# The last adapter's finish in two parts, the last two tiles in step, their rows stored by two other queues

**Profiler page.** How to read it: one execution, slowest core, us unless ns; L and a number is a source line. 1 busy time by engine, 2 the same in 40 slices (tenths; PEclk the granted TensorE clock), 3 DMA queues, 4 the chain that set the end, 5 groups by cost and what they waited for, 6 DMA issues and landing times.

```text
span 219.3 us, 3238 instructions
## 1 busy us (share of the span) xinstructions
PE 185.2 (84%) x1101; PEld 160.0 (73%) x1101; DVE 122.0 (56%) x304; ACT 82.7 (38%) x174; POOL 71.5 (33%) x82
## 2 busy tenths in 40 slices
PE   0599967779986899999999999999998799897620
PEld 0588856769864688878888888899997798896410
DVE  5967672794598724996492520225455366536450
ACT  1352733443345903673244440055522344310400
POOL 8386281006245044563360400000133123114232
PEclk9999999999999999999999999999999999999995
DMA  3787389000996011040000000001034321040001
GB/s 98 232 246 202 105 244 245 33 0 4 276 278 199 17 32 64 0 161 34 0 0 0 3 0 0 0 0 51 6 93 145 95 67 54 25 144 24 24 3 48
DMA packets 18298, 17.84 MB, mean 81 GB/s; under 512 B 1953, under 2 KB 16618, under 8 KB 18282
## 3 DMA queue, kind: packets, MB, share of 16 engines
q1 hardware_dynamic: 17096, 14.98, 22.4%
q0 software_dynamic: 1120, 2.63, 4.3%
q10 hardware_dynamic: 66, 0.02, 0.0%
HBM read 16.58 MB, written 1.05 MB: 80 GB/s over the span
## 4 chain that ended last, share of the span: by engine, by line
PE 68%; DVE 13%; issue 6%; ACT 4%; DMA 3%; SPq 3%; POOL 1%; DVEq 0%; ACTq 0%; POOLq 0%
PE bank L603 16%; PE bank L605 15%; PE bank L604 15%; PE bank L721 5%; PE bank L707 5%; DVE g_l L1317 4%; PE bank L700 3%; DMA wuA<-in_L_cond_W_up 2%; PE bank L766 2%; PE bank L665 1%; DMA role_col_i<-in_itok_B 1%; PE bank L653 1%; PE bank L731 1%; SPq L560 1%; ACT g_h L964 1%
## 5 line engine op out<-in xcount | busy, mean ns | idle before, releaser
L1317 DVE TENSOR_TENSOR g_l<-g_full,g_h 128x512 fp32r<-128x512 f32 (+1 forms) x40 | 36.6, 924 | 31.0 <-ACT g_h L964 30.8
L961 ACT ACTIVATE g_full<-bank,vecs 128x512 f32<-128x512 f32 (+1 forms) x40 | 24.2, 604 | 47.9 <-PE bank L605 37.2
L1432 POOL TENSOR_TENSOR rstdA<-rstdA,power 128x1 f32<-128x1 f32 x16 | 9.4, 590 | 50.6 <-DVE rstdA L1181 50.5
L964 ACT ACTIVATE g_h<-bank,vecs 128x512 fp32r<-128x512 f32 (+1 forms) x40 | 23.9, 598 | 0.0
L1396 POOL TENSOR_TENSOR mw_l<-stage,mw_h 128x1024 fp32r<-128x1024 f32 x6 | 15.3, 2546 | 22.2 <-DVE mw_h L1175 22.2
L603 PE MATMUL bank<-ao_h,mw_h 128*128 128x256 f32 (+1 forms) x48 | 16.7, 348 | 0.0
L1396 POOL TENSOR_TENSOR cw_l<-stage,cw_h 128x1024 fp32r<-128x1024 f32 x4 | 10.8, 2714 | 17.6 <-DVE cw_h L1175 17.6
L603 PE MATMUL bank<-ao_h,cw_h 128*128 128x512 f32 x32 | 13.2, 413 | 3.7 <-ACT g_h L964 3.7
L603 PE MATMUL bank<-g_h,mw_h 128*128 128x256 f32 (+1 forms) x48 | 16.2, 338 | 0.0
L603 PE MATMUL bank<-cms_h,mw_h 128*128 128x256 f32 (+1 forms) x48 | 15.3, 318 | 0.0
L604 PE MATMUL bank<-cms_l,mw_h 128*128 128x256 f32 (+1 forms) x48 | 15.3, 318 | 0.0
(11 more groups left out here) (232 smaller groups left out, 457.6 us busy)
## 6 DMA issues: line engine op xcount, KB each, us to landing
stage<-in_L_cond_mW SPq DMA_DIRECT2D x6, 512.0 KB, 3.5
wdA<-in_L_cond_W_down SPq DMA_DIRECT2D x20, 128.0 KB, 2.5
wuA<-in_L_cond_W_up SPq DMA_DIRECT2D x20, 128.0 KB, 2.9
stage<-in_L_cond_cW SPq DMA_DIRECT2D x4, 512.0 KB, 4.0
wdB<-in_L_cond_W_down SPq DMA_DIRECT2D x10, 128.0 KB, 2.3
wuB<-in_L_cond_W_up SPq DMA_DIRECT2D x10, 128.0 KB, 3.0
table_gamma<-in_L_cond_ln_w SPq DMA_DIRECT2D x1, 384.0 KB, 6.1
table_beta<-in_L_cond_ln_b SPq DMA_DIRECT2D x1, 384.0 KB, 8.1
```

The source lines that it names most:

```text
L961: act.activation(g_full[n % 2][:, 0:width], bank[b][:, 0:width], ACT.Gelu, bias=bias)
L964: act.activation(g[0][:, j, 0:width], bank[b][:, 0:width], ACT.Gelu, bias=bias).then_inc(g_high, 1)
L1317: dve.tensor_tensor(g[1][:, j, 0:width], g_full[n % 2][:, 0:width], g[0][:, j, 0:width].bitcast(F32), ALU.subtract).then_inc(g_ready, 1)
L1432: pool.tensor_tensor(var[:, k, 1:2], var[:, k, 0:1], power[:, :], ALU.pow).then_inc(done, 1)
```

**Timings so far.**

| what | value |
|---|---|
| median of three runs | 221.39 us (220.43 to 221.4) |
| profiled execution, its own time | 221.08 us |
| profiled execution, span | 219.3 us |
| granted clock, mean | 0.987 |
| TensorE matmul busy | 185.2 us (84%) |
| VectorE busy | 122.0 us (56%) |
| ScalarE busy | 82.7 us (38%) |
| GpSimd busy | 71.5 us (33%) |
| chain that ended last | PE 68%, DVE 13%, issue 6%, ACT 4%, DMA 3%, SPq 3%, POOL 1% |

**Reference program.**

```python
h = gelu(einsum('bsh,bhk->bsk', x, W_down[role]) + b_down[role][:, None, :])
y = x + einsum('bsk,bkh->bsh', h, W_up[role]) + b_up[role][:, None, :]
mean = jnp.mean(y, axis=-1, keepdims=True)
var = jnp.mean(jnp.square(y - mean), axis=-1, keepdims=True)
y = (y - mean) * jax.lax.rsqrt(var + 1e-5)
out = y * gamma[role][:, None, :] + beta[role][:, None, :]
```

**Modification.** The step `finish3` is split on VectorE. `close` subtracts the mean and multiplies by gamma right behind the statistics of the tile, and `finish` multiplies by the reciprocal deviation and adds beta one half tick later; for tiles 0 to 5 the second part comes one tick earlier than the whole did. Tiles 6 and 7 leave the ticks: behind the last quarter each of their steps is done for both tiles before the next begins, up to layer 3's `down`; after that come `up` 6, `close` 6, `up` 7, `finish` 6, `close` 7, `finish` 7. GpSimd's `finish` does nothing for tiles 6 and 7. Their four sequences of 32 rows each are stored by direct DMAs with a row number from a register, two on SyncE's queue and two on ScalarE's. SyncE loads its four registers behind its last weight issue, ScalarE one in each of the first four hidden steps of phase 2. SyncE waits for all eight stores at the end.

```diff
...
 PASSES = FULL + 2 * len(MESSY)
 ORDER = {0: (0, 1, 2, 3, 6, 7, 4, 5), 2: tuple(range(WIN)), 3: tuple(range(WIN))}
 HALF_FULL = 4
+LAST = (WIN - 2, WIN - 1)
 LN_EPS = 1e-5
 SCALE = float(D) ** -0.5
...
              ("fold", 0, 1), ("fold_low", 0)]
     first = (("up0", 1), ("center0", 2), ("down0", 0), ("load0", -1), ("turn0", 3))
-    last_a = (("down2", 0), ("down3", 2), ("center2", 1), ("finish3", 4))
-    last_b = (("load2", -1), ("up2", 0), ("turn2", 1), ("up3", 2))
+    last_a = (("down2", 0), ("down3", 2), ("center2", 1), ("finish3", 3))
+    last_b = (("load2", -1), ("up2", 0), ("turn2", 1), ("up3", 2), ("close3", 2))
     def tick0(t):
...
 
-    starts = {0: 0, 1: 1, 2: 2, 3: 3, 4: 6, 5: 7, 6: 11, 7: 12}
+    starts = {0: 0, 1: 1, 2: 2, 3: 3, 4: 6, 5: 7}
     def half_tick(n):
         for name, late in (last_a, last_b)[n % 2]:
...
             if unit != ("hidden", 3, 0):
                 half_tick(n)
                 n += 1
-    while n < 2 * (starts[WIN - 1] + 5):
+    while n < 2 * (starts[MESSY[1]] + 4):
         half_tick(n)
         n += 1
+    for name, layer in (("load", 2), ("down", 2), ("up", 2), ("center", 2), ("turn", 2), ("down", 3)):
+        for c in LAST:
+            steps.append((name, layer, c))
+    for name, c in (("up", 0), ("close", 0), ("up", 1), ("finish", 0), ("close", 1), ("finish", 1)):
+        steps.append((name, 3, LAST[c]))
     return steps
 
...
+        last_done = sem("last_done")
...
         def filling(p):
             return (p + 2) % STAGE, (p + 2) // STAGE + 1
+
+        def load_row(eng, c, j):
+
+            return eng.value_load(from_row_i[S * j:S * j + 1, row_column(c):row_column(c) + 1], min_val=0, max_val=N - S)
+
+        def store(eng, c, j, row):
+
+            eng.dma_start(out.rearrange("b s d -> (b s) d")[bass.ds(row, S), :],
+                          yB[c % YSLOTS][S * j:S * (j + 1), :]).then_inc(last_done, 16)
         down_w = {0: "L0_cond_W_down", 2: "L2_cond_W_down", 3: "L3_cond_W_down"}
         up_w = {0: "L0_cond_W_up", 2: "L2_cond_W_up", 3: "L3_cond_W_up"}
...
             for n in range(WSLOTS, PASSES):
                 adapter_weights(2, n)
                 adapter_weights(3, n)
+            sp.wait_ge(rows_in_ready, 1)
+            row = {(c, j): load_row(sp, c, j) for c in LAST for j in range(0, 2)}
+            for c in LAST:
+                sp.wait_ge(out_ready, c + 1)
+                for j in range(0, 2):
+                    store(sp, c, j, row[c, j])
+            sp.wait_ge(last_done, 16 * WB * len(LAST))
 
         @block.tensor
...
+            row = {}
+
+            def finish(layer, c):
+
+                if c in LAST:
+                    act.wait_ge(out_ready, c + 1)
+                    for j in range(2, WB):
+                        store(act, c, j, row[c, j])
+
             def hidden(phase, j):
                 n, width = phase * JT + j, PHASES[phase][1]
                 b = ring_bank(phase, j)
+                if phase == 2 and j < 4:
+                    if j == 0:
+                        act.wait_ge(rows_in_ready, 1)
+                    row[LAST[j // 2], 2 + j % 2] = load_row(act, LAST[j // 2], 2 + j % 2)
                 act.wait_ge(hidden_ps, n + 1)
                 bias = vecs[:, (CB1 if phase < 2 else MB1) + j:(CB1 if phase < 2 else MB1) + j + 1]
                 if n >= 2:
...
-                  "load": load, "down": down, "turn": lambda layer, c: (turn2 if layer else turn0)(c), "values": values,
+                  "load": load, "down": down, "turn": lambda layer, c: (turn2 if layer else turn0)(c), "values": values, "finish": finish,
...
                 dve.tensor_scalar(yA[k][:, :], bank[chain_bank(layer, c)][:, 0:D], mvA[:, k, 0:1], rstdA[:, k, 1:2],
                                   ALU.subtract, ALU.mult).then_inc(normA_ready, 1)
-            def finish(layer, c):
+            def tables_of(c):
+                if c in MESSY:
+                    return [token_table[name][c - MESSY[0]][:, :] for name in ("gamma3", "beta3")]
+                r = role[full_column(c)]
+                return [table[name][:, bass.ds(r, 1), :].rearrange("p r n -> p (r n)") for name in ("gamma3", "beta3")]
+
+            def close(layer, c):
+
                 k = c % YSLOTS
                 if c == 0:
                     dve.wait_ge(tables_in, 2 * 16)
-                if c in MESSY:
-                    if c == MESSY[0]:
-                        dve.wait_ge(token_tables_in, 2 * len(MESSY) * 16)
-                    gamma, beta = (token_table[name][c - MESSY[0]][:, :] for name in ("gamma3", "beta3"))
-                else:
-                    r = role[full_column(c)]
-                    gamma, beta = (table[name][:, bass.ds(r, 1), :].rearrange("p r n -> p (r n)")
-                                   for name in ("gamma3", "beta3"))
-                dve.wait_ge(rstdB_ready, c + 1)
+                if c == MESSY[0]:
+                    dve.wait_ge(token_tables_in, 2 * len(MESSY) * 16)
                 if c >= YSLOTS:
                     dve.wait_ge(out_done[k], 16 * (c // YSLOTS))
                 dve.scalar_tensor_tensor(out=yB[k][:, :], in0=bank[chain_bank(3, c)][:, 0:D], scalar=mvB[:, k, 0:1],
-                                         in1=gamma, op0=ALU.subtract, op1=ALU.mult).then_inc(normB_ready, 1)
+                                         in1=tables_of(c)[0], op0=ALU.subtract, op1=ALU.mult).then_inc(normB_ready, 1)
+
+            def finish(layer, c):
+                k = c % YSLOTS
+                dve.wait_ge(rstdB_ready, c + 1)
                 dve.wait_ge(normB_ready, c + 1)
                 dve.scalar_tensor_tensor(out=yB[k][:, :], in0=yB[k][:, :], scalar=rstdB[:, k, 1:2],
-                                         in1=beta, op0=ALU.mult, op1=ALU.add).then_inc(out_ready, 1)
+                                         in1=tables_of(c)[1], op0=ALU.mult, op1=ALU.add).then_inc(out_ready, 1)
             def split(h):
                 dve.wait_ge(x1_window, KD * (HALF_FULL if h == 0 else FULL))
...
             def finish(layer, c):
+                if c in LAST:
+                    return
                 column = row_column(c)
                 pool.wait_ge(out_ready, c + 1)
                 pool.indirect_dma_start(
...
                 if name in do:
                     do[name](*args)
             for k in range(YSLOTS):
-                pool.wait_ge(out_done[k], 16 * len(range(k, WIN, YSLOTS)))
+                pool.wait_ge(out_done[k], 16 * sum(c not in LAST for c in range(k, WIN, YSLOTS)))
 
 def kernel(**inputs):
```

More of the change, by code:

```diff
@@ L1352, in _ @@
                    "codes": targets,
-                  "weights": weights, "load": load, "down": down, "turn": turn, "up": up, "center": center, "finish": finish,
+                  "weights": weights, "load": load, "down": down, "turn": turn, "up": up, "center": center, "close": close, "finish": finish,
                   "split": split, "scores": scores, "probs": soften, "mix": mix,
```

**After the run.** The edit saved 3.3% of the run time.

The median fell from 221.39 to 214.6 us (four runs, 212.53 to 215.38). The ratio is 0.967, with a 95% interval of 0.9625 to 0.9716, so 6.3 to 8.3 us less. The profiled execution after took 214.72 us with a span of 212.8 us, 6.5 us less than the span before.

What follows compares the result with a forecast made beforehand. The prediction took TensorE as the limit up to the last quarter of the MLP, then a serial tail of engines waiting on each other. Gains of 0.5 and 1.2 us, 1.7 in all, took 221.39 to 219.7 us, range 218.5 to 221.2.

Steps and rivals of the forecast that it cites:

- TensorE is the limit up to the end of the MLP, and splitting the finish of tiles 0 to 5 only moves VectorE work that has room: Before the last quarter of the MLP: TensorE sets the time, so the split finish was given no gain there.
- Two direct issues need about 0.9 us, where GpSimd's store needed 2.2, and the landing stays at 2.5 us: After the last pass: two direct issues on each of two queues replace GpSimd's turn and issue, gaining 1.2 to 1.3 us.
- Tile 7 gains, tile 6 loses, about 0.5 us in all: Tail behind the last quarter: paired steps and VectorE's full queue end the last pass near 212.5 us, before at 213.04.
- the forecast of 3.7 to 3.8: Tail, from tile 6's last `up`, near 208.7 us: VectorE's two statistics and four passes take 3.7 to 3.8 us.
- the strongest way to a loss: ScalarE's four register loads before phase 2's activations each delay TensorE 1 us: 2.3 us loss, 223.7 us; slower by over 0.5%: 0.07.

**Why the prediction was wrong.**

I forecast 1.7 us less and 219.7 us; the kernel took 214.6 us, 6.8 us less. The direction was right, and the gain was four times the forecast. The main cause is that two places where time was lost stood outside my sum: a wait of TensorE for a PSUM bank, worth 3.2 us, and GpSimd's end of the program, worth about 2.0 us.

**TensorE is the limit up to the end of the MLP, and splitting the finish of tiles 0 to 5 only moves VectorE work that has room: this step failed.** In the stretch from the start of the MLP to the end of its last quarter TensorE was busy for 128.8 of 135.9 us, but it stood still twice, 0.46 and 1.79 us, for the finish's first pass on VectorE to release the bank that layer 3's `down` of a later tile writes. The first pass needs the mean alone; as part of the whole finish it stood two ticks behind the statistics. Put right behind them it frees the bank in time, and the stretch falls from 135.92 to 132.73 us. With that move alone, second pass and stores left in place, it fell to 132.77 us and the bank wait was gone from the trace. So the early first pass alone accounts for this part, and the earlier second pass and stores add nothing that shows. The two waits are 2.25 of the 3.2 us. Of the rest, about 0.5 us stand at the first `down` of a tile that mixes roles, where TensorE was idle for 0.96 us in the kernel before and 0.45 us in the kernel after; VectorE writes the input of this `down`, and in the kernel before both passes of a finish stood ahead of that, which would explain it. The last 0.4 us I have not traced to one instruction.

**Two direct issues need about 0.9 us, where GpSimd's store needed 2.2, and the landing stays at 2.5 us: mis-sized, 1.2 us forecast, 2.9 us measured.** From the last pass to the end of the span it was 6.26 us before and 3.34 us after; with the new stores and SyncE's wait for them alone it was 3.43 us. This stretch has three pieces. The last store starts 1.22 us behind the last pass before, and 1.08 us after. From its start to its landing it takes 2.4 and 1.8 us. From the landing to the end of the span it is 2.6 and 0.5 us. The first piece gained only 0.1 us, and the end of the last issue came 1.40 us behind the pass, not 0.9. The landing brought 0.6 us, and the time between landing and end 2.1 us, a term that I had not looked at. It belongs to the engine that waits last: with the stores on the new queues and only the final wait moved from SyncE back to GpSimd, in one execution, the stretch grew from 3.34 to 5.36 us.

**Tile 7 gains, tile 6 loses, about 0.5 us in all: 0.03 us measured, for a reason that I had not listed.** From the end of the last quarter to tile 7's last pass it was 13.46 us before and 13.43 us after. VectorE's queue from tile 6's statistics on took 3.59 us, close to the forecast of 3.7 to 3.8. But tile 6's last `up` ended 9.8 us behind the last quarter, not 9.1, since TensorE's granted clock stood at half rate while both tiles passed `down`. Doing each step for both tiles leaves TensorE idle in longer pieces: it was busy for 1.26 of the 3 us up to the fall of the clock, against 1.51 us over the same 3 us behind the last quarter with the tiles staggered, where the clock stayed at full rate. With seven extra matmuls in those pauses it stayed at full rate too, and the stretch fell to 11.98 us: the clock cost 1.45 us here.

The 0.03 us are two larger effects that cancel. Staggered as before, with the other parts of the change kept, the stretch took 12.52 us at full rate: the finish in two parts gained 0.94 us there, most of it because tile 6's two passes no longer stand behind tile 7's statistics (from the end of these to the end of the last pass it was 2.1 us before and 1.3 us in that run). Putting the tiles side by side then lost 0.91 us as it stands, and would win 0.5 us with the clock held. These are traced executions; the medians of the three, 214.6, 215.09 and 213.88 us with runs 2 to 4 us apart, do not separate them.

**The register loads did not hold up TensorE.** As the strongest way to a loss I had supposed that each of ScalarE's four register loads delays TensorE by 1 us. With the stores and the loads alone, the stretch that holds them was 135.98 us, against 135.92 us before.

**The sum.** Bank 3.2, end of the span 2.9, the tail 0.0, and 0.4 us in the first stretch, which no part of the change touches and which varied by 3.7 us between traces, give the 6.5 us of the two spans. The first two, each found again with its part alone, give 6.0 to 6.1 us. What the medians show beyond that can be the first stretch; no run separates it.

**What to carry to other kernels.**

Before calling a stage bound by one engine, ask the trace what that engine waits for in that stage alone; with TensorE busy for 95% of a stretch, 2.25 us of it were still waits for a PSUM bank, and 3.2 us could be won. When work is split, look at what each part is the last reader of, and put the part that frees a bank as early as its inputs allow. At the end of a kernel, follow the path past the last landing: which engine waits last was worth 2.0 us here, more than the last store's 1.8 us from issue to landing. When two chains are put in step, look at the granted clock in the pauses that this makes.

**What the runs showed of the hardware.**

With GpSimd as the last engine to wait the program ended 2.0 us later than with SyncE in the same place (5.36 against 3.34 us behind the last pass, one trace each). What fills these 2 us is not in the trace.

Direct stores of 32 KB from SyncE's and ScalarE's queues took 0.32 to 0.42 us to issue and landed 1.7 us (median) after their start; an indirect store of a whole tile from GpSimd took 1.0 us and landed after 2.4 to 2.6 us at the end of the kernel. The Trainium skill, DMA: Bandwidth & Descriptors, section SWDGE vs HWDGE vs iDMA, says that hardware generated descriptors are set up faster; the trace agrees, though the two stores also differ in size and kind.

TensorE's granted clock fell from 1.00 to 0.50 in the middle of the tail, where TensorE had been busy for 1.26 of 3 us, and the next 3.4 us ran at 1.2 GHz; it did so in both traces with the tiles side by side and no extra matmuls. With the pauses filled, or with the tiles staggered, it stayed at 1.00 there. A float32 matmul call of 128x128 came out as two instructions of about 0.115 us each in steady flow (13 calls as 26 instructions), twice what I had counted for a filler.
